# The three parts of B made in a stretch of their own, or chunk by chunk beside the tiles

## The chip, the cores and the metric

The kernel runs on one core of one Trainium2 chip. The core has five engines that run beside each other and meet only at semaphores: TensorE (PE in the profile), VectorE (DVE), ScalarE (ACT), GpSimd (POOL) and SyncE (SP), which here issues most DMAs. The metric is the time of one execution in microseconds (us), lower is better.

## The reference, cut to what matters

The whole program is one layer of a selective-scan convolution block, then an attention layer and a mixture of experts. Only the first part matters here, and of it only what is made ahead of the scan:

```python
xz = x @ w_in
xc, z = jnp.split(xz, 2, axis=-1)
xc = conv3x3_per_channel(xc, conv_w) + conv_b
xa = jax.nn.silu(xc)
x_flat = xa.reshape(b, L, D_INNER)          # b = 4 images, L = 4096 positions, D_INNER = 256
x_dbl = x_flat @ w_xproj                    # 8 + 16 + 16 columns
dts, Bp, Cp = jnp.split(x_dbl, [DT_RANK, DT_RANK + D_STATE], axis=-1)
dts = dts @ w_dt                            # delta, later softplus(dts + b_dt)
...
h = h * dA + (d_i * u_i)[..., None] * b_i[:, None, :]   # the scan: uses delta, delta*u and B of each position
```

The kernel feeds the products of the scan to TensorE in bfloat16. To lose no accuracy it keeps B, and delta times u as well, as a sum of three bfloat16 parts: the first is the value rounded to bfloat16, the second is what is left rounded again, and the third is what is then left.

## The kernel before, in words

The program has five phases, one after the other. The change touches only phase 1, the function project_and_convolve, which lasts from the start to 1335 us and goes through the 4 images one by one. Per image it does this:

1. VectorE makes the statistics and the normalised image; TensorE projects it (8 chunks of 512 positions for each half of the channels, and 32 tiles of 128 positions for the gate), and ScalarE moves the results out of PSUM.
2. VectorE convolves three quarters of the data tap by tap, TensorE the last quarter as matmuls with diagonal weights, and ScalarE applies silu and makes a reversed copy.
3. The stretch of B. TensorE computes x_dbl in 8 chunks of 512 positions (line 589). ScalarE copies each chunk out of PSUM into xd (line 426) and at once makes the first bfloat16 part of its 16 rows of B (line 429, b_lead); VectorE subtracts it (line 506, b_rest); ScalarE rounds what is left to the second part (line 421, b_middle, b_mid); VectorE subtracts that (line 502) and copies the result to the third part (line 503, b_last). SyncE stores the three parts with three DMAs per chunk (line 346). The parts lie in bpart, which has two slots, so line 429 of chunk k waits until the DMAs of chunk k-2 have landed (semaphores b_out0 and b_out1).
4. The stretch of tiles. The 4096 positions are 32 tiles of 128, in 8 portions of 4 (PARTS, PART_TILES; one portion is also 512 positions, as many as a chunk of B). For each portion TensorE makes delta (line 614, into dl), VectorE adds the bias (line 537) and goes through softplus with ScalarE (lines 540, 446, 544, 545, 451, 549, 550), and SyncE stores delta (line 368). For each tile TensorE turns xa and xr into up (lines 600, 604); VectorE makes skip (line 516) and du = delta times u (line 520); ScalarE rounds du to its first part (line 436); GpSimd subtracts it (line 382); ScalarE rounds what is left (line 439); VectorE makes the third part (line 523); SyncE stores all three with one DMA of 768 KB (line 357), and skip after every second tile (line 361).

Every engine has its own fixed order of instructions, written out in the code. The portions are interleaved: while the tiles of portion q-1 are worked on, delta of portion q is made. Line 523 of a tile stands two tiles behind its line 520 (LAG=2), du and dp have three slots (R=3), skip has two slots of two tiles. So line 436 of tile j waits for the landing of the drive DMA of tile j-3, and line 516 of every second tile for the landing of a skip DMA of two pairs before. SyncE takes its queue in order: a wait at its head holds every DMA behind it.

GpSimd has nothing in phase 1 but a memset and line 382. A Count is a semaphore with the number of increments that it gets per image; wait(engine, count, image, n) waits for the n-th increment of that image.

Of the kernel before, what the change touches and what calls it, by code (L numbers as in the profile page):

```python
# [254 lines left out]
CHUNK=512; CHUNKS=TOK//CHUNK  # L255
# [24 lines left out]
def project_and_convolve(nc, d):  # L280

    with ExitStack() as ctx:
# [3 lines left out]
        def count(name,per,step=1): return Count(sem(name),per,step)  # L286
# [22 lines left out]
        u_full=count("u_full",TILES); u_taken=count("u_taken",TILES)  # L309
        norm=count("norm",CHUNKS+5+CHUNKS); std_ready=count("std_ready",1)  # L310
        conv=count("conv",3*TAPS); silus=count("silus",3); turned=count("turned",2)
        b_lead=count("b_lead",CHUNKS); b_rest=count("b_rest",CHUNKS); b_mid=count("b_mid",CHUNKS); b_last=count("b_last",2*CHUNKS)
        b_out=[count(f"b_out{n}",CHUNKS//2*3,16) for n in range(2)]; c_out=count("c_out",2,16)
        v_steps=count("v_steps",PARTS*5); e_ready=count("e_ready",PARTS); l_ready=count("l_ready",PARTS)
        delta_out=[count(f"delta_out{n}",PARTS,16) for n in range(2)]
# [7 lines left out]
        def wait(eng,c,image,n): eng.wait_ge(c.sem,c.at(image,n))  # L323
# [7 lines left out]
        def _(sp):  # L331
# [5 lines left out]
            drive_d=d["drive"].rearrange("(g b) x -> g b x",b=BATCH)  # L337
            x_in.inc(sp.dma_start(xn[:,:], d["x_t"][0]))
            def store_image(b,last):
                for k in range(CHUNKS):  # L340

                    wait(sp,b_last,b,2*(k+1))
                    row=0
                    for i,terms in enumerate((3,2,1)):
                        n=2*terms
                        b_out[k%2].inc(sp.dma_start(bterm[b,:,row:row+n,k*CHUNK:(k+1)*CHUNK], bpart[B_ROW:B_ROW+16,k%2,i,:].unsqueeze(1).broadcast_to((16,n,CHUNK))))
                        row+=n
# [14 lines left out]
                for q in range(PARTS+1):  # L362

                    for j in range(max(0,(q-1)*PART_TILES-LAG),q*PART_TILES-LAG): store_tile(j)
                    if q<PARTS:
                        wait(sp,v_steps,b,5*q+5)
                        for h in range(2):
                            delta_out[q%2].inc(sp.dma_start(delta_d[h,b,q*PART_TILES*TILE*DH:(q+1)*PART_TILES*TILE*DH].rearrange("(j t e) -> t j e",t=TILE,e=DH), delta[:,q%2,:,h*DH:(h+1)*DH]))
# [5 lines left out]
        @block.gpsimd  # L374
        def _(pool):
            pool.memset(padded[:,:,:],0.0).then_inc(borders,1)
            res.credit(pool)
            with pool.Fori(0,BATCH) as b:
                for j in range(TILES):

                    wait(pool,hi,b,j+1)
                    res.inc(pool.tensor_tensor(du[:,j%R,:],du[:,j%R,:],dp[:,j%R,0,:],ALU.subtract))  # L382

        @block.scalar
        def _(act):
            for c in (mm_taken,std_ready,silus,turned,e_ready,l_ready,hi,mid,b_lead,b_mid,gate_ready,*gate_out): c.credit(act)
            act.wait_ge(w_ld,16*len(loads)); act.wait_ge(borders,1)
            with act.Fori(0,BATCH) as b:
# [35 lines left out]
                for k in range(CHUNKS):  # L424
                    wait(act,mm_full,b,XD+k+1)
                    mm_taken.inc(act.activation(xd[:,k*CHUNK:(k+1)*CHUNK],mm[(XD+k)%2][0:XD_ROWS,:],ACT.Copy))

                    wait(act,mm_taken,b,XD+k+1); wait(act,b_out[k%2],b,3*(k//2))
                    b_lead.inc(act.activation(bpart[B_ROW:B_ROW+16,k%2,0,:],xd[B_ROW:B_ROW+16,k*CHUNK:(k+1)*CHUNK],ACT.Copy))
                    if k: b_middle(k-1)  # L430
                b_middle(CHUNKS-1)
                def lead(j):

                    wait(act,u_taken,b,j+1)
# [8 lines left out]
                for q in range(PARTS+1):  # L443
                    if q<PARTS:
                        wait(act,v_steps,b,5*q+1)
                        e_ready.inc(act.activation(ex[:,:],ex[:,:],ACT.Exp))
                    if q:
                        for j in range((q-1)*PART_TILES,(q-1)*PART_TILES+2): parts(j)
                    if q<PARTS:
                        wait(act,v_steps,b,5*q+3)  # L450
                        l_ready.inc(act.activation(ln[:,:],ln[:,:],ACT.Ln))
                    if q:
                        for j in range((q-1)*PART_TILES+2,q*PART_TILES): parts(j)
                middle(TILES-1)

        @block.vector
        def _(dve):
            for c in (norm,dl_taken,conv,b_rest,b_last,v_steps,u_taken,dp_ready,skip_ready): c.credit(dve)
            dve.wait_ge(w_ld,16*len(loads))
            for t in range(TAPS):  # L460
                dve.tensor_scalar(tapdiag[:,t,:],ident[:,:],conv_w[:,1,t:t+1],None,ALU.mult).then_inc(setup,1)
# [2 lines left out]
            with dve.Fori(0,BATCH) as b:  # L464
# [30 lines left out]
                for t in range(TAPS):  # L495
                    for r in range(2): tap(0,r,t,2*t+r-1)
                for t in range(TAPS): tap(1,1,t,2*TAPS+t)
                def b_finish(k):

                    rest=bres[B_ROW:B_ROW+16,k%2,:]  # L500
                    wait(dve,b_mid,b,k+1)
                    b_last.link(dve,b,dve.tensor_tensor(rest,rest,bpart[B_ROW:B_ROW+16,k%2,1,:],ALU.subtract))
                    b_last.inc(dve.tensor_copy(bpart[B_ROW:B_ROW+16,k%2,2,:],rest))
                for k in range(CHUNKS):
                    wait(dve,b_lead,b,k+1); wait(dve,b_last,b,2*(k-1))
                    b_rest.inc(dve.tensor_tensor(bres[B_ROW:B_ROW+16,k%2,:],xd[B_ROW:B_ROW+16,k*CHUNK:(k+1)*CHUNK],bpart[B_ROW:B_ROW+16,k%2,0,:],ALU.subtract))
                    if k: b_finish(k-1)
                b_finish(CHUNKS-1)
                def take_tile(j):
                    n=j%R  # L510
                    u=up[j%2][:,:].rearrange("p (h k e) -> p h k e",h=2,k=DIRS)
# [37 lines left out]
                        v_steps.link(dve,b,dve.scalar_tensor_tensor(out=ln[:,:],in0=flat,scalar=0.0,in1=ln[:,:],op0=ALU.max,op1=ALU.add))  # L549
                        v_steps.link(dve,b,dve.tensor_tensor(flat,ln[:,:],ex[:,:],ALU.subtract))  # L550
                for j in range(TILES-LAG,TILES): last_part(j)
                for c in (norm,dl_taken,conv,b_rest,b_last,v_steps,u_taken,dp_ready,skip_ready): c.done()

        @block.tensor
        def _(pe):
# [713 lines left out]
```

## Time and profile before

| | us |
|---|---|
| median of 3 runs | 7422.96 (7421.13 to 7425.88) |
| the profiled execution: its own time | 7420.09 |
| its span, first to last instruction | 7418.3 |
| busy in the span: PE, DVE, ACT, POOL | 6124.6, 5871.9, 4709.6, 3420.8 |

Phase 1 is the first seven of the 40 slices of the page. In the first image the stretch of B begins at 108.04 us, where ScalarE copies the first chunk, and VectorE comes to the first addition of delta at 150.33 us. The tiles of that image end at 341 us.

A row of a timeline gives start, duration, engine, line and operation, what is written and read, how many instructions were merged in the row, and in brackets how long the engine had stood idle and what ended it. SPq and ACTq are the instruction queues of SyncE and ScalarE, whose rows show the issuing of a DMA and not its flight. Where a row merges several instructions, its duration reaches from the first's start to the last's end.

### The profile page before, as it was taken

To read this page: it belongs to the slowest core of one execution; us is meant where nothing else is said; L and a number is where in the kernel's file an instruction comes from. 1 tells how busy PE (TensorE), PEld (TensorE's weight loads), DVE (VectorE), ACT (ScalarE), POOL (GpSimd) and SP (SyncE) were. 2 spreads that over 40 slices of the span, in tenths; PEclk is the share of its full clock that TensorE was granted. 3 is DMA by queue.
4 is the path that set the end of the run, shared out by engine and by line. 5 is a ranking of instruction groups with operands and counts; after the bars stand their busy time and mean duration, and the time that the engine had idled before them with its cause. 6 is when DMAs were issued, how large, how long until landed. Compare 5 with 4: busy or idle time off the path is not lost. (4 is left out here: it accounts for less than half of the span.)

```text
span 7418.3 us, 307134 instructions
## 1 busy us (share of the span) xinstructions
PE 6124.6 (83%) x108086; PEld 3407.8 (46%) x108086; DVE 5871.9 (79%) x17280; ACT 4709.6 (63%) x15714; POOL 3420.8 (46%) x2161
## 2 busy tenths in 40 slices
PE   6877878688888888888888888885559898898878
PEld 3433434355555555555555555554443333333444
DVE  6768677799999999999999999995646565666766
ACT  3544545699999999999999999992113333332000
POOL 0312213566666666666666666663442122223555
PEclk8576675799999999999999999997779999998887
DMA  2434434677777777777777777778970000000000
GB/s 77 166 102 149 117 112 149 161 147 149 148 148 148 148 147 149 147 148 147 149 148 148 148 147 148 147 148 209 260 196 12 15 13 14 18 11 24 26 27 26
DMA packets 708086, 869.76 MB, mean 117 GB/s; under 512 B 149648, under 2 KB 583712, under 8 KB 682528
## 3 DMA queue, kind: packets, MB, share of 16 engines
q1 hardware_dynamic: 690464, 850.66, 52.2%
q10 hardware_dynamic: 17408, 16.78, 0.6%
q8 instruction: 69, 1.13, 0.1%
q14 instruction: 145, 1.19, 0.1%
HBM read 615.58 MB, written 251.66 MB: 117 GB/s over the span
## 5 line engine op out<-in xcount | busy, mean ns | idle before, releaser
L204 DVE TENSOR_TENSOR ss_state<-ss_decay,ss_state 128x172 f32<-128x172 f32 (+1 forms) x12288 | 3340.9, 335 | 244.2 <-ACT ss_hcopy L165 146.9
L242 PE MATMUL ss_state<-ss_drive,ss_bdiag 128*32 128x172 bf16 (+1 forms) x49152 | 2991.2, 249 | 465.5 <-DVE ss_state L204 307.0
L165 ACT ACTIVATE ss_hcopy<-ss_state 128x172 f32<-128x172 f32 x12285 | 3138.4, 312 | 124.8 <-DVE ss_state L204 32.9
L242 PEld LDWEIGHTS ss_state<-ss_drive,ss_bdiag 128*32 128x32 bf16 x49152 | 1268.9, 93 | 1756.7 <-DVE ss_state L204 999.6
L230 PE MATMUL ss_y<-ss_hcopy,ss_cdiag 128*32 128x86 f32 (+1 forms) x49152 | 1978.3, 237 | 5.0 <-issue 5.0
L147 POOL TENSOR_TENSOR ss_decay<-ss_delta,ss_neg_a 128x1024 f32<-128x1024 f32 x512 | 1212.8, 2369 | 1294.3 <-DMA ss_delta<-scratch_delta 1033.2
L230 PEld LDWEIGHTS ss_y<-ss_hcopy,ss_cdiag 128*32 128x32 f32 x49152 | 1186.4, 108 | 26.8 <-issue 5.7
L132 POOL TENSOR_TENSOR ss_bdiag<-ss_bstream,ss_bmask 48x1024 bf16<-48x1024 bf16 x512 | 966.3, 1887 | 132.6 <-DMA ss_bstream<-scratch_bterm 84.3
L160 ACT ACTIVATE ss_decay<-ss_decay 128x256 f32<-128x256 f32 x2048 | 835.4, 408 | 15.9 <-POOL ss_decay L147 15.9
L382 POOL TENSOR_TENSOR pc_du<-pc_du,pc_dp 128x1024 f32<-128x1024 f32 x128 | 293.0, 2291 | 1026.6 <-ACT pc_dp L436 1026.6
L881 POOL TENSOR_TENSOR at_ev<-at_v,at_er 128x1024 f32<-128x1024 f32 x128 | 241.3, 1895 | 627.6 <-DVE at_er L937 309.4
L900 ACT ACTIVATE at_v<-at_vb 128x1024 f32<-128x1024 f32 x128 | 131.0, 1023 | 423.7 <-PE at_vb L1006 423.4
L1180 PE MATMUL ex_eb<-ex_ew,ex_tt 128*128 128x512 f32 x512 | 308.3, 758 | 59.6 <-DVE ex_pr L1152 59.5
L436 ACT ACTIVATE pc_dp<-pc_du 128x1024 bf16<-128x1024 f32 x128 | 136.9, 1069 | 264.8 <-DMA scratch_drive<-pc_dp 182.1
L195 DVE COPY ss_ysb<-ss_y 128x128 f32<-128x128 f32 x1024 | 288.4, 282 | 1.8 <-PE ss_y L230 1.8
L1013 PE MATMUL at_wb<-at_ev,at_upto 128*128 128x512 f32 x512 | 250.6, 612 | 37.1 <-POOL at_ev L881 37.1
L1013 PE MATMUL at_wb<-at_ev,at_beyond 128*128 128x512 f32 x512 | 246.7, 604 | 33.5 <-DVE at_wr L946 33.5
L1006 PE MATMUL at_vb<-at_wv,at_tt 128*128 128x512 f32 x512 | 254.4, 621 | 9.9 <-ACT at_v L900 9.9
L992 PE MATMUL at_kb<-at_tt,at_wk 128*128 128x512 f32 x512 | 250.9, 629 | 10.6 <-ACT at_tt L890 8.5
L946 DVE TENSOR_TENSOR at_wr<-at_wb,at_er 128x1024 f32<-128x1024 f32 x128 | 156.3, 1221 | 125.7 <-PE at_wb L1013 124.7
L1089 POOL TENSOR_TENSOR ex_pr<-ex_pr 128x512 f32<-128x512 f32 x128 | 161.8, 1264 | 198.6 <-DVE ex_pr L1152 198.5
L950 DVE TENSOR_REDUCE at_mean<-at_wr 128x128 f32<-128x1024 f32 x128 | 244.7, 1912 | 2.8
(185 smaller groups left out, 6944.4 us busy)
## 6 DMA issues: line engine op xcount, KB each, us to landing
ss_delta<-scratch_delta SPq DMA_DIRECT2D x512, 512.0 KB, 8.2
scratch_drive<-pc_dp SPq DMA_DIRECT2D x128, 768.0 KB, 3.8
ss_drive<-scratch_drive SPq DMA_DIRECT2D x512, 192.0 KB
ss_drive<-scratch_drive SPq DMA_DIRECT2D x512, 128.0 KB
scratch_y<-ss_ysb SPq DMA_DIRECT2D x1024, 64.0 KB
ss_drive<-scratch_drive SPq DMA_DIRECT2D x512, 64.0 KB
md_ys<-scratch_y SPq DMA_DIRECT2D x128, 256.0 KB, 4.4
md_ys<-scratch_y SPq DMA_DIRECT2D x256, 128.0 KB, 4.0
```

The source lines that it names most:

```text
L132: pool.tensor_tensor(bdiag[0:TROWS,q],src,m,ALU.mult).then_inc(bd_ready,1)
L147: pool.tensor_tensor(steps(decay),steps(delta),neg_a[:,:].unsqueeze(1).broadcast_to((128,BLK,DH)),ALU.mult).then_inc(scaled,1)
L160: act.activation(d,d,ACT.Exp,scale=DECAY_SCALE).then_inc(decay_ready,1)
L165: act.activation(flat(hcopy[:,c,(s-1)%HRING,:],c),flat(state[c][(s-1)%2],c),ACT.Copy).then_inc(copied[c],1)
L195: dve.tensor_copy(ysb[:,n,k*w:(k+1)*w],ybank[n][:,k*w:(k+1)*w]).then_inc(y_ready,1)
L204: op=dve.tensor_tensor(split(state[c][s%2],c),a,split(state[c][(s-1)%2],c),ALU.mult)
L230: op=pe.matmul(of_chunk(ybank[b%2][r*COLS:(r+1)*COLS,:],c)[:,k,:],cdiag[:,b%2,at0:at0+COLS],split(hcopy[:,c,(m*QUAD+r)%HRING,:],c)[:,k,:], ...
L242: op=pe.matmul(split(state[c][s%2][rows,:],c),bdiag[:,q,t].rearrange("p n g -> p (n g)")[:,rows],of_chunk(drive[:,q,t*DIRS*DH:(t+1)*DIRS*D ...
L382: res.inc(pool.tensor_tensor(du[:,j%R,:],du[:,j%R,:],dp[:,j%R,0,:],ALU.subtract))
L1006: ins=pe.matmul(vb[:,n*512:(n+1)*512],tt[:,g%2,i*TILE:(i+1)*TILE],wv[:,n*512:(n+1)*512],start=True,stop=True)
L1013: ins=pe.matmul(wb[:,n*512:(n+1)*512],(upto,beyond)[part][:,:],ev[:,j%2,n*512:(n+1)*512],start=(j==0 and part==0),stop=True,skip_group_che ...
L1180: ins=pe.matmul(eb_[j%2][:,n*512:(n+1)*512],tt[:,g%2,i*TILE:(i+1)*TILE],ew[:,n*512:(n+1)*512],start=True,stop=True)
```

## The change

The part of step 3 that makes and stores the parts of B leaves that stretch. There ScalarE now only copies the 8 chunks. The rest is done once per portion in the stretch of tiles: ScalarE makes the first part of chunk q after portion q-1's tiles (b_first), and the second part of chunk q-1 just before that (b_middle). Both subtractions go from VectorE to GpSimd: b_residue(0) ahead of the first tile, then b_finish(k) and b_residue(k+1) behind the subtraction of the last tile of portion k. The second subtraction writes the bfloat16 part itself, so the copy of line 503 is gone. SyncE stores chunk q-1 behind the first two tiles of that portion and ahead of delta of portion q.

```diff
-                for k in range(CHUNKS):
-                    wait(sp,b_last,b,2*(k+1))
+                def store_b(k):
+                    wait(sp,b_last,b,k+1)
...
                     for j in range(max(0,(q-1)*PART_TILES-LAG),q*PART_TILES-LAG): store_tile(j)
+                    if q: store_b(q-1)
                     if q<PARTS:
...
         @block.gpsimd
+                def b_residue(k):
+                    wait(pool,res,b,res.n); wait(pool,b_last,b,k); wait(pool,b_lead,b,k+1)
+                    b_rest.inc(pool.tensor_tensor(bres[...],xd[...],bpart[...0...],ALU.subtract))
+                    wait(pool,b_rest,b,k+1)
+                def b_finish(k):
+                    wait(pool,res,b,res.n); wait(pool,b_mid,b,k+1)
+                    b_last.inc(pool.tensor_tensor(bpart[...2...],bres[...],bpart[...1...],ALU.subtract))
+                    wait(pool,b_last,b,k+1)
+                b_residue(0)
                 for j in range(TILES):
                     wait(pool,hi,b,j+1)
                     res.inc(pool.tensor_tensor(du[:,j%R,:],du[:,j%R,:],dp[:,j%R,0,:],ALU.subtract))
+                    if j%PART_TILES==PART_TILES-1:
+                        b_finish(j//PART_TILES)
+                        if j+1<TILES: b_residue(j//PART_TILES+1)
...
         @block.scalar
                     mm_taken.inc(act.activation(xd[:,k*CHUNK:(k+1)*CHUNK],mm[(XD+k)%2][0:XD_ROWS,:],ACT.Copy))
-
+                def b_first(k):
                     wait(act,mm_taken,b,XD+k+1); wait(act,b_out[k%2],b,3*(k//2))
                     b_lead.inc(act.activation(bpart[...0...],xd[...],ACT.Copy))
-                    if k: b_middle(k-1)
-                b_middle(CHUNKS-1)
...
                         for j in range((q-1)*PART_TILES+2,q*PART_TILES): parts(j)
+                        b_middle(q-1)
+                    if q<PARTS: b_first(q)
...
         @block.vector
-                def b_finish(k):
-                    wait(dve,b_mid,b,k+1)
-                    b_last.link(dve,b,dve.tensor_tensor(rest,rest,bpart[...1...],ALU.subtract))
-                    b_last.inc(dve.tensor_copy(bpart[...2...],rest))
-                for k in range(CHUNKS):
-                    wait(dve,b_lead,b,k+1); wait(dve,b_last,b,2*(k-1))
-                    b_rest.inc(dve.tensor_tensor(bres[...],xd[...],bpart[...0...],ALU.subtract))
-                    if k: b_finish(k-1)
-                b_finish(CHUNKS-1)
```

On ScalarE, in the stretch of B, these rows stood after the first copy of a chunk (pc_xd is the chunk, pc_bpart its parts, pc_bres what is left after the first):

```order
L426 ACTIVATE pc_xd<-pc_mm 80x512
L429 ACTIVATE pc_bpart<-pc_xd 16x512
L323 ISA
L421 ACTIVATE pc_bpart<-pc_bres 16x512
L323 REGISTER_ALU
L426 ACTIVATE pc_xd<-pc_mm 80x512
```

Now the copies of the chunks follow each other, and behind the last of them stand the exponential and logarithm of the first portion; the first part of chunk 0 comes after these:

```order
L439 ACTIVATE pc_xd<-pc_mm 80x512
L323 REGISTER_ALU
L439 ACTIVATE pc_xd<-pc_mm 80x512
L323 ISA
L457 ACT_TABLE_LOAD
L457 ACTIVATE pc_ex<-pc_ex 128x1024
L323 REGISTER_ALU
L462 ACT_TABLE_LOAD
L462 ACTIVATE pc_ln<-pc_ln 128x1024
L323 REGISTER_ALU
L442 ACTIVATE pc_bpart<-pc_xd 16x512
```

All work on the parts has left the space between the copies. On SyncE's queue, at the end of each portion, this now stands behind the skip store of a pair of tiles, where before the two stores of delta followed directly:

```order
L360 DMA scratch_skip<-pc_skip 128x2x256
L323 ISA
L345 ISA
L345 DMA scratch_bterm<-pc_bpart 16x6x512
L345 ISA
L345 DMA scratch_bterm<-pc_bpart 16x4x512
L345 ISA
L345 DMA scratch_bterm<-pc_bpart 16x2x512
L323 REGISTER_ALU
L368 ISA
L368 DMA scratch_delta<-pc_delta 128x4x128
```

Three DMAs, and a wait ahead of the first, moved in front of the delta stores and so in front of the drive stores of the portion's last two tiles. On GpSimd, where before the subtractions of the tiles followed each other, two small ones now stand behind every fourth:

```order
L391 TENSOR_TENSOR pc_du<-pc_du,pc_dp 128x1024
L385 TENSOR_TENSOR pc_bpart<-pc_bres,pc_bpart 16x512
L323 REGISTER_ALU
L381 TENSOR_TENSOR pc_bres<-pc_xd,pc_bpart 16x512
L323 REGISTER_ALU
L391 TENSOR_TENSOR pc_du<-pc_du,pc_dp 128x1024
```

The next tile's subtraction moved behind both of them.

## Rows read from the trace of the kernel before

**Rows 1.** Waits of VectorE from 0 to 1400 us: total us, times, longest

```profile
DVE pc_bres L506 <- ACT pc_bpart L429: 190.5, 32, 21.8
DVE pc_skip L516 <- DMA scratch_skip<-pc_skip: 103.6, 40, 6.7
```

**Rows 2.** Waits of ScalarE from 0 to 1400 us

```profile
ACT pc_bpart L429 <- DMA scratch_bterm<-pc_bpart: 99.6, 24, 4.8
```

**Rows 3.** Timeline of ScalarE, first image, stretch of B

```profile
108.04 0.57 ACT L426 ACTIVATE pc_xd<-pc_mm 80x512 f32<-80x512 f32 x1
...
122.10 0.63 ACT L429 ACTIVATE pc_bpart<-pc_xd 16x512 bf16<-16x512 f32 x1 [4.27 <-DMA scratch_bterm<-pc_bpart]
...
128.17 0.63 ACT L429 ACTIVATE pc_bpart<-pc_xd 16x512 bf16<-16x512 f32 x1 [4.30 <-DMA scratch_bterm<-pc_bpart]
```

**Rows 4.** Timeline of TensorE, first image, stretch of B (four matmul rows a chunk)

```profile
108.67 7.95 PE L589 MATMUL pc_mm<-pc_xa,pc_w_x 128*80 128x512 f32 x12 [6.24 <-ACT pc_xd L426]
117.88 1.94 PE L589 MATMUL pc_mm<-pc_xa,pc_w_x 128*80 128x512 f32 x4 [1.26 <-ACT pc_xd L426]
123.92 3.53 PE L589 MATMUL pc_mm<-pc_xa,pc_w_x 128*80 128x512 f32 x4 [4.09 <-ACT pc_xd L426]
...
132.70 3.77 PE L614 MATMUL pc_dl<-pc_w_dt,pc_xd 8*128 8x256 f32 x8
```

**Rows 5.** Timeline of TensorE, second image: the same delta matmuls

```profile
465.57 1.99 PE L614 MATMUL pc_dl<-pc_w_dt,pc_xd 8*128 8x256 f32 x8
```

**Rows 6.** Busy time by window: PE, PEld, DVE, ACT, POOL, PEclk, DMA share, GB/s

```profile
66.00:94.00 28.00, 28.00 (x66) 12.28 (x65) 23.35 (x11) 2.06 (x3) 0.00 (x0) 1.00 0.03 9
108.70:113.40 4.70, 4.70 (x6) 1.59 (x7) 2.38 (x4) 2.96 (x5) 0.00 (x0) 0.50 0.00 0
113.40:116.60 3.20, 3.20 (x7) 0.76 (x5) 0.00 (x0) 0.54 (x2) 0.00 (x0) 0.92 0.52 62
112.60:118.00 5.40, 4.14 (x9) 1.14 (x8) 1.19 (x2) 2.14 (x4) 0.00 (x0) 0.88 0.32 38
186.00:188.00 2.00, 2.00 (x11) 1.11 (x10) 2.00 (x2) 0.00 (x0) 1.00 (x1) 0.50 1.00 349
```

**Rows 7.** Timeline of VectorE, first image, start of the tiles

```profile
150.33 1.29 DVE L537 TENSOR_TENSOR pc_delta<-pc_dl,pc_b_dt 128x512 f32<-128x512 f32 x2
```

**Rows 8.** Groups of instructions from 0 to 1500 us: busy, mean ns

```profile
L382 POOL TENSOR_TENSOR pc_du<-pc_du,pc_dp 128x1024 f32<-128x1024 f32 x128 | 293.0, 2291 | 1026.6 <-ACT pc_dp L436 1026.6
L139 POOL TENSOR_TENSOR ss_cdiag<-ss_call,ss_cmask 128x128 f32<-128x128 f32 x10 | 4.1, 408 | 0.0
L506 DVE TENSOR_TENSOR pc_bres<-pc_xd,pc_bpart 16x512 f32<-16x512 f32 x32 | 21.8, 681 | 190.5 <-ACT pc_bpart L429 190.5
```

**Rows 9.** Timeline of all engines, first image, from the last tile of portion 0

```profile
178.47 2.65 POOL L382 TENSOR_TENSOR pc_du<-pc_du,pc_dp 128x1024 f32<-128x1024 f32 x1 [2.83 <-ACT pc_dp L436]
179.28 1.16 SPq L368 DMA_DIRECT2D scratch_delta<-pc_delta  x2
180.72 1.49 DVE L540 SCALAR_TENSOR_TENSOR pc_ex<-pc_delta 128x1024 f32<-128x1024 f32 x1
182.24 1.09 ACT L446 ACTIVATE pc_ex<-pc_ex 128x1024 f32<-128x1024 f32 x1 [1.59 <-DVE pc_ex L540]
183.59 1.21 DVE L523 TENSOR_TENSOR pc_dp<-pc_du,pc_dp 128x1024 bf16<-128x1024 f32 x1
184.85 2.16 POOL L382 TENSOR_TENSOR pc_du<-pc_du,pc_dp 128x1024 f32<-128x1024 f32 x1 [3.72 <-ACT pc_dp L436]
184.96 3.67 SPq L357 DMA_DIRECT2D scratch_drive<-pc_dp  x2
186.19 1.90 DVE L523 TENSOR_TENSOR pc_dp<-pc_du,pc_dp 128x1024 bf16<-128x1024 f32 x1
192.79 0.42 DVE L516 TENSOR_TENSOR pc_skip<-pc_up,pc_d 128x256 f32<-128x256 f32 x1 [2.83 <-DMA scratch_skip<-pc_skip]
```

**Rows 10.** Timeline of SyncE's queue, first image, one chunk of B

```profile
112.58 1.39 SPq L346 DMA_DIRECT2D scratch_bterm<-pc_bpart  x3
```

More of the change, by code:

```diff
@@ L311, in project_and_convolve @@
         conv=count("conv",3*TAPS); silus=count("silus",3); turned=count("turned",2)
-        b_lead=count("b_lead",CHUNKS); b_rest=count("b_rest",CHUNKS); b_mid=count("b_mid",CHUNKS); b_last=count("b_last",2*CHUNKS)
+        b_lead=count("b_lead",CHUNKS); b_rest=count("b_rest",CHUNKS); b_mid=count("b_mid",CHUNKS); b_last=count("b_last",CHUNKS)
         b_out=[count(f"b_out{n}",CHUNKS//2*3,16) for n in range(2)]; c_out=count("c_out",2,16)
@@ L376, in _ @@
             pool.memset(padded[:,:,:],0.0).then_inc(borders,1)
-            res.credit(pool)
+            for c in (res,b_rest,b_last): c.credit(pool)
             with pool.Fori(0,BATCH) as b:
+                def b_residue(k):
+                    wait(pool,res,b,res.n); wait(pool,b_last,b,k); wait(pool,b_lead,b,k+1)
+                    b_rest.inc(pool.tensor_tensor(bres[B_ROW:B_ROW+16,k%2,:],xd[B_ROW:B_ROW+16,k*CHUNK:(k+1)*CHUNK],bpart[B_ROW:B_ROW+16,k%2,0,:],ALU.subtract))
+                    wait(pool,b_rest,b,k+1)
+                def b_finish(k):
+                    wait(pool,res,b,res.n); wait(pool,b_mid,b,k+1)
+                    b_last.inc(pool.tensor_tensor(bpart[B_ROW:B_ROW+16,k%2,2,:],bres[B_ROW:B_ROW+16,k%2,:],bpart[B_ROW:B_ROW+16,k%2,1,:],ALU.subtract))
+                    wait(pool,b_last,b,k+1)
+                b_residue(0)
                 for j in range(TILES):
@@ L382, in _ @@
                     res.inc(pool.tensor_tensor(du[:,j%R,:],du[:,j%R,:],dp[:,j%R,0,:],ALU.subtract))
+                    if j%PART_TILES==PART_TILES-1:
+                        b_finish(j//PART_TILES)
+                        if j+1<TILES: b_residue(j//PART_TILES+1)
+                for c in (res,b_rest,b_last): c.done()
         @block.scalar
@@ L457, in _ @@
         def _(dve):
-            for c in (norm,dl_taken,conv,b_rest,b_last,v_steps,u_taken,dp_ready,skip_ready): c.credit(dve)
+            for c in (norm,dl_taken,conv,v_steps,u_taken,dp_ready,skip_ready): c.credit(dve)
             dve.wait_ge(w_ld,16*len(loads))
@@ L497, in _ @@
                 for t in range(TAPS): tap(1,1,t,2*TAPS+t)
-                def b_finish(k):
-                    rest=bres[B_ROW:B_ROW+16,k%2,:]
-                    wait(dve,b_mid,b,k+1)
-                    b_last.link(dve,b,dve.tensor_tensor(rest,rest,bpart[B_ROW:B_ROW+16,k%2,1,:],ALU.subtract))
-                    b_last.inc(dve.tensor_copy(bpart[B_ROW:B_ROW+16,k%2,2,:],rest))
-                for k in range(CHUNKS):
-                    wait(dve,b_lead,b,k+1); wait(dve,b_last,b,2*(k-1))
-                    b_rest.inc(dve.tensor_tensor(bres[B_ROW:B_ROW+16,k%2,:],xd[B_ROW:B_ROW+16,k*CHUNK:(k+1)*CHUNK],bpart[B_ROW:B_ROW+16,k%2,0,:],ALU.subtract))
-                    if k: b_finish(k-1)
-                b_finish(CHUNKS-1)
                 def take_tile(j):
@@ L551, in _ @@
                 for j in range(TILES-LAG,TILES): last_part(j)
-                for c in (norm,dl_taken,conv,b_rest,b_last,v_steps,u_taken,dp_ready,skip_ready): c.done()
+                for c in (norm,dl_taken,conv,v_steps,u_taken,dp_ready,skip_ready): c.done()
         @block.tensor
```

## The prediction, on record before the result

> **What bounds the kernel now.** I first read the waits of VectorE over phase 1, because it is the busiest engine there. Its longest wait is for the first part of B: 190.5 us over 32 chunks [rows 1]. Some of this passes behind the convolution; the rest is the stretch of B. Then I asked what holds ScalarE, which VectorE waits for. Line 429 waits 99.6 us for the landing of the stores of B, in 24 of the 32 chunks (those from the third on in each image) [rows 2]. So the stretch goes at the pace of a ring with two slots: about 6.1 us a chunk, 4.3 of them idle [rows 3]. TensorE shows the same. It makes a chunk in 1.94 us or 3.53 us and then stands, since ScalarE has not emptied the bank [rows 4]. No engine is busy there; the stretch costs what the trip of the stores costs.
>
> The stretch of tiles has another limit. VectorE waits in all 103.6 us for landings of skip [rows 1]. At the end of a portion one sees the chain: GpSimd's subtraction ends at 187.01, line 523 at 188.09, SyncE issues drive and skip, and line 516 goes on at 192.79 when skip has landed [rows 9]. What delays this chain lengthens the kernel. What ends ahead of it is free.
>
> **What goes.** Chunks 0 and 1 are ready in the banks when ScalarE comes at 108.04 [rows 3]; TensorE starts chunk 2 at 108.67. In before it already makes chunks 2, 3 and 4 without a stop, to 108.67 + 7.95 = 116.62 [rows 4]. After the change nothing stops it later: a copy takes 0.57 us [rows 3], less than a chunk of matmuls at either clock. So the end of the stretch is TensorE's own work: three more chunks, the two delta matmul pairs behind them, which in before passed during the stretch, and the additions of line 537.
>
> The term depends on TensorE's clock. The granted clock is 0.50 (1.2 GHz) up to about 113.4, after TensorE had stood idle, and 0.92 in the following window, nearly all at 2.4 GHz [rows 6]. In before it falls back after the pauses, which is why the chunk at 123.92 takes 3.53 us and not 1.94 [rows 4]. In 28 us of unbroken convolution it stays at 1.00 [rows 6]. I take the high level for the three chunks and for delta: 3 x 1.94 = 5.8; delta 1.99 as in the second image [rows 5]; the last addition, half of 1.29, 0.65 [rows 7]. 116.62 + 5.8 + 2.0 + 0.65 = 125.1, against 150.33 + 1.29 = 151.62 [rows 7]. That is 26.5 us an image. At the low level throughout it is 6 chunks x 3.6 (3.53, rounded up for the start of a chunk) + 3.77 + 0.65 = 26.0, ending at 134.7: 16.9 us. The other images have the same pattern. Over 4 images: 106 us at the high level, 68 at the low.
>
> **What comes, in the tiles.** ScalarE gets lines 429 and 421 once a portion, 0.63 us each by the first of them [rows 3], 1.26 us together. They stand ahead of an exponential for which ScalarE had waited 1.59 us [rows 9]: hidden, with 0.33 us to spare. If that cover went, at most 1.26 us a portion would show. VectorE loses its three operations; they stood in the stretch already counted.
>
> GpSimd gets two subtractions of 16x512 a portion. No row shows one. Between 408 ns for 128 columns and 2291 for 1024 [rows 8] a straight line gives 408 + 384 x 1883/896 = 1215 ns at 512 columns. Bounds: VectorE's 0.68 us for the same shape from below, 2.29 from above [rows 8]; I take 1.2, since the number of columns and not of partitions sets GpSimd's duration if the line holds. Its gap between the last subtraction of a portion and the next is 3.72 us, from 181.12 to 184.85 [rows 9]. 2 x 1.2 and the waits between them fit if nothing disturbs them. But something does: VectorE and GpSimd hinder each other. Line 523 takes 1.21 us alone and 1.90 when a GpSimd subtraction runs until 187.01; it ends 1.08 after that, so it had stood still [rows 9]. Line 540, at 180.72 and with 1.49 us for as many columns as line 523's 1.21, had waited for the subtraction before it as well. The first new subtraction will meet line 540, and the second perhaps line 523 at 183.59. I see b_finish end at about 183.2, b_residue at 184.5: the next subtraction moves by 0 to 0.4 us.
>
> SyncE gets a wait and three issues of B, 1.39 us [rows 10]. Queued behind them are delta's two (1.16 us) and the drive of the portion's third tile, issued at 184.96 [rows 9]. 183.2 + 1.4 + 1.2 = 185.8, so that drive goes 0.8 us later. The next drive follows line 523 at 188.09 and is issued by 184.96 + 3.67 = 188.63 [rows 9], skip behind it; by then the queue is empty again. The DMA engines: a chunk of B takes 5.40 x 0.32 = 1.7 us of all sixteen [rows 6]. At 349 GB/s [rows 6] delta's 512 KB take 1.5 and a drive's 768 KB 2.3 us. In before the engines were empty before each drive; now B, delta and the two drives follow almost without gap from 184.2, and skip should land at 193.2 to 193.5 and not 192.79. Together I take 0.5 us a portion (bounds 0 and 2.5: the latter if all 1.7 us of B and 0.8 us of late issue showed). There are 7 such places an image, 28 in all: 14 us.
>
> At the start of the tiles b_residue(0) meets lines 549 and 550, at the end b_finish(7) meets line 523: each 0 to 1.2, I take 0.6, so 1.2 us an image, 5 us. At the end of the phase the stores of the last chunk of B stand ahead of the last two drives: 1.7 us, rounded to 2. Nothing else of the trip of B's stores comes back: a slot is used again two portions later, some 40 us.
>
> **The sum.** -106 + 14 + 5 + 2 = -85. The profiled execution took 7420.1, the median of the runs is 2.9 above it: 7420.1 - 85 + 2.9 = 7338.
>
> GpSimd is the slower engine for this work: line 382 does 1024 columns in 2.29 us, VectorE 512 in 0.68 [rows 8]. The Trainium skill says under "GPSIMD Engine Reference" (Engine selection) not to put elementwise operations with two inputs there, as they are about twice as slow; the trace agrees. It weighs nothing here, where GpSimd was idle and VectorE is relieved. The same page (Specifications) says that GpSimd shares its SBUF interfaces with VectorE, which collides with instructions of two SBUF inputs; 1.21 against 1.90 us above agrees. Taken to its end this rule is the second rival below.
>
> **The rivals.**
> 1. TensorE's clock stays low, or falls again, in the last chunks. For it: within one stretch of before a chunk took 1.94 and then 3.53 us, and at 132.70 the delta matmuls took 3.77 and not 1.99 us [rows 4, 5]. Against it: each fall there follows a pause. Then -68 + 21 = -47: 7376.
> 2. Every new subtraction holds VectorE for its whole length. 64 x 1.2 = 77 us in place of my 19: -106 + 77 + 2 = -27, 7396. Speaks against it that lines 516, 520 and 537 read PSUM and run in that gap too, and that VectorE waits 2.83 us for skip at every second pair [rows 9].
> 3. Slower than before: SyncE stands at b_last. The wait holds delta, two drives and skip; ScalarE then waits for a free slot of dp, gives GpSimd its next tile later, and b_last of the next portion is late again. It decides when it costs more than (106 - 7)/28 = 3.5 us a portion; as SyncE has 188.1 - 185.8 = 2.3 us in hand, b_last would have to come at about 189 and not 183.2. It would take subtractions of 3 us and more each. At 4.5 us a portion: -106 + 126 + 7 = +27, 7450.
> 4. The stretch does not shrink, because something other than the stores paces it. ScalarE's 4.3 us of idle time a chunk end with the landing, and no other wait is in it. I give it almost nothing.
>
> **Chances.** My forecast 0.70, rival 1 0.15, rival 2 0.10, rival 3 0.03, no change 0.02. The low end is the full 106 us with 2 of costs, 7422.96 - 104 = 7319, and a little for chunks 3 and 4, where the clock might rise sooner: 7315. The high end covers rival 1 with a dearer portion (+0.5 x 28 = 14): 7390. 0.2% is 15 us, about what can be told from no change. Faster 0.95, same 0.02, slower 0.03.
>
> **What would show it.** In the profile after, line 589 should show six chunks without a pause from 108.67 to about 122.5, at 1.94 us each from the third on, then the delta matmuls, and line 537 at about 124. The wait of 99.6 us for the stores of B should be gone. GpSimd's new lines should take 1.2 us, 2 where VectorE interferes. The stretch of tiles, 150 to 341 in before, should grow by 4 to 6 us an image; the four images should each be some 21 us shorter and everything behind phase 1 the same. I would be wrong if the chunks take 3.6 us to the end, if line 516 waits over 1 us longer at each fourth tile, or if SyncE shows long waits for b_last with drives issued late.

## The result and the profile after

The changed kernel takes 7346.66 us (median of 4 runs, 7342.56 to 7351.09); the kernel before, with a further run beside these, takes 7422.05 (4 runs, 7413.36 to 7425.88). The ratio is 0.990, with a 95% interval of 0.9883 to 0.9917. That is 75 us faster, where 85 were forecast. The profiled execution took 7342.56 us; its span is 7340.8 us, 77.5 below the span before, and the table below adds up to that.

To see where the time went I cut phase 1 of each image in two at one instruction that both kernels have: the first pass of VectorE's exponent argument (`pc_ex<-pc_delta`, line 540 before, 542 after). The front runs from the first statistics of an image to there, the tiles from there to the next image's statistics (in the last image to the end of the last third part, line 523 or 525). All are read from the timelines of VectorE.

| us, sum of 4 images | before | after | difference | forecast |
|---|---|---|---|---|
| fronts | 558.9 | 445.8 | -113.1 | -106 |
| tiles | 758.2 | 792.5 | +34.3 | +19 |
| end of the tiles to the first VectorE instruction of phase 2 | 8.1 | 10.2 | +2.1 | +2 |
| everything behind | 6080.2 | 6079.3 | -0.9 | 0 |

Each term has the sign that was forecast. The front gave 7 us more than forecast and the tiles cost 15 us more, nearly twice their term.

The front first. This is the timeline of the kernel after, first image, ScalarE, TensorE and VectorE in the stretch that was the stretch of B:

```profile
108.65 1.06 ACT L439 ACTIVATE pc_xd<-pc_mm 80x512 f32<-80x512 f32 x2
109.28 12.85 PE L591 MATMUL pc_mm<-pc_xa,pc_w_x 128*80 128x512 f32 x24 [7.64 <-ACT pc_xd L439]
...
120.45 0.59 ACT L439 ACTIVATE pc_xd<-pc_mm 80x512 f32<-80x512 f32 x1 [1.12 <-PE pc_mm L591]
122.06 3.90 PE L616 MATMUL pc_dl<-pc_w_dt,pc_xd 8*128 8x256 f32 x16
122.16 0.59 ACT L439 ACTIVATE pc_xd<-pc_mm 80x512 f32<-80x512 f32 x1 [1.12 <-PE pc_mm L591]
...
123.22 0.69 DVE L539 TENSOR_TENSOR pc_delta<-pc_dl,pc_b_dt 128x512 f32<-128x512 f32 x1 [33.52 <-PE pc_dl L616]
124.08 0.69 DVE L539 TENSOR_TENSOR pc_delta<-pc_dl,pc_b_dt 128x512 f32<-128x512 f32 x1 [0.17 <-PE pc_dl L616]
```

All 24 matmul rows of the six last chunks stand in one row without a pause, 12.8 us, where [rows 4] show pieces with waits between them. Now ScalarE waits 1.12 us for each of the last chunks, and TensorE no longer for ScalarE: TensorE is the bound of this stretch. The second addition of delta ends at 124.77; before it was 151.62 [rows 7]. That the wait for the stores was the cause is shown by an experiment below, before_8slots.

The longest waits from 0 to 1320 us, after (total us, times, longest):

```profile
DVE pc_delta L539 <- PE pc_dl L616: 132.5, 8, 34.2
DVE pc_skip L518 <- DMA scratch_skip<-pc_skip: 117.4, 35, 7.2
```

The first takes the place of the 190.5 us for the first part of B [rows 1] and still holds the last of the convolution. The 99.6 us for the landing of the stores of B [rows 2] are gone. The wait for skip grew from 103.6 [rows 1] to 117.4 us.

GpSimd and the line that suffers, from 0 to 1400 us (busy us, mean ns of one, idle before):

```profile
L391 POOL TENSOR_TENSOR pc_du<-pc_du,pc_dp 128x1024 f32<-128x1024 f32 x128 | 306.7, 2398 | 344.1 <-ACT pc_dp L447 344.1
L525 DVE TENSOR_TENSOR pc_dp<-pc_du,pc_dp 128x1024 bf16<-128x1024 f32 x128 | 224.2, 1752 | 10.9 <-ACT pc_dp L450 10.7
L385 POOL TENSOR_TENSOR pc_bpart<-pc_bres,pc_bpart 16x512 bf16<-16x512 f32 x32 | 61.1, 1911 | 2.5
L381 POOL TENSOR_TENSOR pc_bres<-pc_xd,pc_bpart 16x512 f32<-16x512 f32 x32 | 38.7, 1209 | 488.9 <-ACT pc_bpart L442 482.0 <-POOL pc_bpart L385 6.9
```

The new subtractions take 1.21 us (381) and 1.91 (385), as forecast. But the tile's own subtraction rose from 2291 ns [rows 8] to 2398.

The end of portion 0 on all engines but TensorE, after, which answers to [rows 9]:

```profile
152.49 2.65 POOL L391 TENSOR_TENSOR pc_du<-pc_du,pc_dp 128x1024 f32<-128x1024 f32 x1 [2.86 <-ACT pc_dp L447]
154.73 1.50 DVE L542 SCALAR_TENSOR_TENSOR pc_ex<-pc_delta 128x1024 f32<-128x1024 f32 x1
155.22 2.04 POOL L385 TENSOR_TENSOR pc_bpart<-pc_bres,pc_bpart 16x512 bf16<-16x512 f32 x1
156.26 1.09 ACT L457 ACTIVATE pc_ex<-pc_ex 128x1024 f32<-128x1024 f32 x1 [0.41 <-DVE pc_ex L542]
157.42 1.37 SPq L345 DMA_DIRECT2D scratch_bterm<-pc_bpart  x3
157.50 1.17 POOL L381 TENSOR_TENSOR pc_bres<-pc_xd,pc_bpart 16x512 f32<-16x512 f32 x1 [0.24 <-POOL pc_bpart L385]
157.61 2.14 DVE L525 TENSOR_TENSOR pc_dp<-pc_du,pc_dp 128x1024 bf16<-128x1024 f32 x1
158.87 2.90 POOL L391 TENSOR_TENSOR pc_du<-pc_du,pc_dp 128x1024 f32<-128x1024 f32 x1 [0.20 <-ACT pc_dp L447]
159.05 0.96 SPq L368 DMA_DIRECT2D scratch_delta<-pc_delta  x2
160.32 3.08 SPq L356 DMA_DIRECT2D scratch_drive<-pc_dp  x2
161.14 1.70 DVE L525 TENSOR_TENSOR pc_dp<-pc_du,pc_dp 128x1024 bf16<-128x1024 f32 x1
...
165.23 1.07 ACT L447 ACTIVATE pc_dp<-pc_du 128x1024 bf16<-128x1024 f32 x1 [5.48 <-DMA scratch_drive<-pc_dp]
168.07 0.42 DVE L518 TENSOR_TENSOR pc_skip<-pc_up,pc_d 128x256 f32<-128x256 f32 x1 [3.36 <-DMA scratch_skip<-pc_skip]
```

Count both from the exponent argument (180.72 before, 154.73 after). Two things differ from the forecast. First, GpSimd: its next tile starts at +4.14 (before +4.13), so not late at all, but takes 2.90 us and not 2.16 and ends at +7.04 instead of +6.29. It meets a line 525 that had been held by line 381 and itself takes 2.14 us instead of 1.21. Second, SyncE: the stores of delta, which went out at -1.44 before, now follow B at +4.32, and the first of the two drives goes at +5.59 instead of +4.24. VectorE goes on with skip at +13.34 instead of +12.07.

What lies behind the last number can be seen in the DMA engines. Windows after (their length, busy us in the window of PE, PEld, DVE, ACT, POOL; then PEclk, DMA share, GB/s), the last chunks of x_dbl and the time between B's stores and the next skip:

```profile
115.30:122.00 6.70, 6.70 (x16) 2.10 (x14) 0.00 (x0) 2.37 (x4) 0.00 (x0) 1.00 0.01 4
160.00:167.00 7.00, 7.00 (x35) 3.72 (x34) 4.68 (x5) 1.77 (x2) 2.39 (x2) 0.50 1.02 325
```

For seven microseconds the sixteen DMA engines had no gap (share 1.02; it can pass 1 because the whole time of a packet is counted where the packet begins). Before, the same seven microseconds, counted from the exponent argument, had a share of 0.74:

```profile
186.00:193.00 7.00, 7.00 (x35) 3.73 (x34) 4.13 (x5) 4.31 (x4) 3.17 (x2) 0.50 0.74 257
```

The first row of after, 115.30 to 122.00, is the clock in the chunks: 1.00, which is 2.4 GHz.

VectorE's own time says how much each of the two is worth, because in the tiles either one of its instructions runs or it stands (an instruction that is held counts as running). Over the four stretches its instructions take 641.5 us after and 619.1 before, 22.4 more; it stands 151.0 us and not 139.0, 12.0 more. Nearly all of the 22.4 is in the third part of du, which is line 523 before and line 525 after (224.2 us above):

```profile
L523 DVE TENSOR_TENSOR pc_dp<-pc_du,pc_dp 128x1024 bf16<-128x1024 f32 x128 | 203.9, 1593 | 11.8 <-ACT pc_dp L439 11.6
```

The 12.0 go with the wait for skip, which grew by 13.8.

So at this result two explanations stood for the 34 us in the tiles. In theory D it is the queue and the DMA engines: B's stores push delta and the drives together. In theory P it is that GpSimd and VectorE hold each other up, as if at a port that both share: the added subtractions lengthen VectorE's and GpSimd's own work. For the gain in front there were two more: S, that the trip of the stores through two slots alone set the pace, and W, that the work on the parts did.

### The profile page after: what moved, and what is told of

Read it like the earlier page. It is cut to its first block and busy times, and to the rows that moved or that the text cites. A ratio compares the mean times of both kernels' runs of the same rounds, so it can differ in the third digit from the quotient of the medians.

```text
span 7340.8 us, 307138 instructions
## 1 busy us (share of the span) xinstructions
PE 6118.5 (83%) x108086; PEld 3402.1 (46%) x108086; DVE 5845.2 (80%) x17184; ACT 4717.9 (64%) x15714; POOL 3536.6 (48%) x2225
## 3 DMA queue, kind: packets, MB, share of 16 engines
q14 instruction: 149, 1.21, 0.1%
## 5 line engine op out<-in xcount | busy, mean ns | idle before, releaser
L447 ACT ACTIVATE pc_dp<-pc_du 128x1024 bf16<-128x1024 f32 x128 | 136.7, 1068 | 291.8 <-DMA scratch_drive<-pc_dp 245.0
L381 POOL TENSOR_TENSOR pc_bres<-pc_xd,pc_bpart 16x512 f32<-16x512 f32 x32 | 38.7, 1209 | 488.9 <-ACT pc_bpart L442 482.0
```

## The experiments

Every kernel was profiled once and read at the same cuts. The ratios come from four executions beside seven of the kernel before (median 7419.36 us); the kernels with one run ran beside the kernel before at 7414.19 us, and the one called both beside the seven. "After" is the changed kernel; the metric is the sum of the four stretches of tiles, 758.2 us before and 792.5 after.

| kernel | fronts | tiles | VectorE runs in them | it stands | of that, for skip | time, us |
|---|---|---|---|---|---|---|
| before | 558.9 | 758.2 | 619.1 | 139.0 | 103.6 | 7422.05 |
| after | 445.8 | 792.5 | 641.5 | 151.0 | 117.4 | 7346.66 |
| delta_first | 448.2 | 777.0 | 641.3 | 135.7 | 102.2 | 7328.68 (one run) |
| store_later | 449.4 | 777.9 | 641.2 | 136.7 | 103.2 | 7338.35 (one run) |
| small_stores | not comparable | 783.6 | 639.8 | 143.8 | 110.0 | 7356.12 (one run, with a fill ahead) |
| short_sub | 453.4 | 763.4 | 618.1 | 145.3 | 109.1 | 7322.11 (one run) |
| both | 446.8 | 756.1 | 617.8 | 138.3 | 103.0 | 7302.42 (one run) |
| before_8slots | 459.3 | 756.3 | 618.8 | 137.5 | 103.5 | 7321.52, ratio 0.9871 (0.9855 to 0.9888) |
| mid_portion | 450.7 | 773.2 | 629.7 | 143.5 | 101.3 | 7324.43, ratio 0.9872 (0.9856 to 0.9889) |
| vector_mid | 442.8 | 767.2 | 697.6 | 69.5 | 34.8 | 7307.00, ratio 0.9853 (0.9836 to 0.9869) |

The whole fronts differ by some 10 us between kernels that do the same work there (442.8 to 453.4), nearly all of it ahead of ScalarE's first copy of a chunk. Counted from that copy, the four images together take 63.6 to 65.7 us in all kernels that have left the parts out of the stretch, 78.1 in before_8slots and 174.3 before.

### delta_first: delta ahead of B in SyncE's queue

```diff
-                    if q: store_b(q-1)
                     if q<PARTS:
...
+                    if q: store_b(q-1)
```

> The changed kernel, with one thing else: on SyncE's queue the two stores of delta stand ahead of the three stores of B, not behind them. Measured by the stretch of tiles of an image, from VectorE's first exponent argument (line 542, portion 0) to the next image's statistics: 190.5 us before, 199.1 after (second image). Theory D (the stores of B, and the delta that waits behind them, fill the DMA engines when the drives and skip of the last two tiles want them): delta's 1.5 us leave the jam, so the stretch falls by about 4 to 6 us an image, to 193 to 195. Theory P (GpSimd's two subtractions hold VectorE and are held by it, and this delays the next subtraction): nothing changes, 198.5 to 199.5.

Measured: 777.0, so 15.5 us less (194.9 us in the second image, as theory D wanted). The rows of the two stores of delta, of B, of the drives and VectorE's next skip, at the place shown of after:

```profile
153.18 1.16 SPq L367 DMA_DIRECT2D scratch_delta<-pc_delta  x2
...
157.31 1.37 SPq L345 DMA_DIRECT2D scratch_bterm<-pc_bpart  x3
...
159.83 3.50 SPq L356 DMA_DIRECT2D scratch_drive<-pc_dp  x2
...
167.49 0.42 DVE L518 TENSOR_TENSOR pc_skip<-pc_up,pc_d 128x256 f32<-128x256 f32 x1 [2.87 <-DMA scratch_skip<-pc_skip]
```

Delta goes out at -1.44 again, as before the change, and skip comes at +12.87 (exponent argument at 154.62). Nothing was changed in the amount of work or of data; only two stores that had been ready no longer stand behind a wait that is not theirs. VectorE's instructions take as long as in after (641.3 us); the whole gain is in its waits, and the wait for skip is back where it was before the change:

```profile
DVE pc_skip L518 <- DMA scratch_skip<-pc_skip: 102.2, 33, 6.3
```

Theory D holds for nearly half of the 34 us.

### store_later: B's stores behind the portion's last two tiles

```diff
-                    for j in range(...): store_tile(j)
-                    if q: store_b(q-1)
+                    for j in range(...):
+                        store_tile(j)
+                        if q>1 and j==(q-1)*PART_TILES-1: store_b(q-2)
...
+                store_b(PARTS-1)
```

> The changed kernel with the stores of B of a portion moved behind the drive and skip stores of that portion's last two tiles, where the DMA engines are idle before the next drive. Delta is stored as early as before the change. Theory D: nearly all of the addition goes, the stretch of tiles falls from 199.1 to 191 to 193 us. Theory P: it falls by less than 2 us, to 197 to 199.

Measured: 777.9 (195.9 in the second image). That is neither theory's forecast, 191 to 193 or 197 to 199. It takes B's stores away from this place altogether, and is worth no more than delta_first. In both the wait for skip (103.2 and 102.2 us) is no longer than before the change, so where B's stores stand costs something only when delta waits behind them.

### small_stores: a sixteenth of the bytes of B

```diff
-  sp.dma_start(bterm[..., k*CHUNK:(k+1)*CHUNK], bpart[...,i,:]...)
+  sp.dma_start(bterm[..., k*CHUNK:k*CHUNK+32],  bpart[...,i,0:32]...)
```

The kernel stores 32 of each 512 columns, and fills the array once with zeros ahead of phase 1, so its whole time can't be compared.

> The changed kernel with the three stores of B of each chunk carrying 32 columns of 512 (the rest of B in memory is zero, filled once in the first image by 48 DMAs while SyncE's queue has nothing to do). The subtractions, the waits and the number of DMAs are those of the changed kernel; only the 1.7 us of DMA time a chunk go. Theory D: the stretch of tiles falls from 199.1 to 193 to 195 us in the second to fourth image. Theory P: it stays at 198 to 199.

Measured: 783.6, 8.9 us less, and 197.1 us in the second and third image: between what D wanted (193 to 195) and what P wanted (198 to 199). 7.2 of the 8.9 are in VectorE's waits. The bytes of B are a part, and the smaller one, of theory D: the order matters more (15.5) than the volume.

### short_sub: the subtractions of B over 16 columns

```diff
-  pool.tensor_tensor(bres[...,k%2,:], xd[...,k*CHUNK:(k+1)*CHUNK], bpart[...,0,:], ALU.subtract)
+  pool.tensor_tensor(bres[...,k%2,0:16], xd[...,k*CHUNK:k*CHUNK+16], bpart[...,0,0:16], ALU.subtract)
```

The same in b_finish; the second and third part of B are left out but for 16 columns of each chunk. The order and the waits stay.

> The changed kernel with both GpSimd subtractions of B over 16 columns and not 512 (so the other columns of the second and third part of B are not computed). GpSimd and VectorE then hardly meet over them. Theory P: nearly the whole addition goes, the stretch of tiles falls from 199.1 to 191 to 192 us. Theory D: the stores of B still stand ahead of delta, the drives and skip, only that b_last comes about 3 us earlier because the subtraction ends earlier; that takes part of the jam away, 193 to 196.

Measured: 763.4, 29.1 us less, and 190.7 us in the second image, about what theory P wanted (191 to 192). Of the 29.1, 23.4 are VectorE's instructions, which last as long as before the change (618.1 us; the third part of du, now line 528, 1594 ns against 1593), and 5.7 are shorter waits. Three rows of the groups of this kernel, and the same place in its timeline:

```profile
L528 DVE TENSOR_TENSOR pc_dp<-pc_du,pc_dp 128x1024 bf16<-128x1024 f32 x128 | 204.1, 1594 | 11.5 <-ACT pc_dp L453 11.4
L388 POOL TENSOR_TENSOR pc_bpart<-pc_bres,pc_bpart 16x16 bf16<-16x16 f32 x32 | 31.0, 969 | 2.5
L384 POOL TENSOR_TENSOR pc_bres<-pc_xd,pc_bpart 16x16 f32<-16x16 f32 x32 | 8.2, 257 | 495.9 <-ACT pc_bpart L445 489.1 <-POOL pc_bpart L388 6.9
```

```profile
154.20 1.49 DVE L545 SCALAR_TENSOR_TENSOR pc_ex<-pc_delta 128x1024 f32<-128x1024 f32 x1
154.69 1.07 POOL L388 TENSOR_TENSOR pc_bpart<-pc_bres,pc_bpart 16x16 bf16<-16x16 f32 x1
155.93 1.37 SPq L345 DMA_DIRECT2D scratch_bterm<-pc_bpart  x3
156.01 0.21 POOL L384 TENSOR_TENSOR pc_bres<-pc_xd,pc_bpart 16x16 f32<-16x16 f32 x1 [0.24 <-POOL pc_bpart L388]
...
157.08 1.21 DVE L528 TENSOR_TENSOR pc_dp<-pc_du,pc_dp 128x1024 bf16<-128x1024 f32 x1
```

The subtraction of 16 columns takes 0.21 us alone and 1.07 when line 545 runs: it ends at 155.76, just behind that line's end at 155.69. So GpSimd waits for VectorE too, here until the other's instruction ends. Line 528 takes its 1.21 us again, since nothing of GpSimd runs when it begins.

The Trainium skill says in "SBUF — State Buffer" (Summary: rules for kernel authors) that where VectorE's instruction has two SBUF inputs and GpSimd's reads SBUF, the second one to issue is blocked until the first has finished. The trace agrees, with 0.21 against 1.07 us on one side and, for the third part of du in after, 1.21 against 2.14 on the other.

But the kernel does not test theory P alone. B's stores go here at +1.73, where after has +2.69, and delta right behind them at +3.35 and not +4.32. Short subtractions also mend the queue; that is where the 5.7 us of waits come from.

### both: short_sub and delta_first together

> The changed kernel with delta stored ahead of B (as delta_first) and the GpSimd subtractions over 16 columns (as short_sub; the other columns of the second and third part are not computed). delta_first took 15.5 us off the sum of tiles of 792.5, short_sub 29.2. If the two causes were additive, nothing of the 34.3 us would be left: 758 or less. If they are one chain (the late subtraction makes the store late, and the store delays delta and the drives), short_sub has already taken most of delta_first's part: 759 to 762.

Measured: 756.1, which is 36.4 us less than after and 2.0 less than before. By the expectation's own line (758 or less) the two causes add up; yet with the parts alone at 15.5 and 29.1 the sum would be 44.6. VectorE's balance tells both apart. Its instructions are 23.7 us shorter, as in short_sub, and delta_first gave nothing of that: this part is the holding alone. Its waits are 12.7 us shorter, where delta_first alone gave 15.3 and short_sub 5.7: here the two are links of one chain, for an earlier subtraction makes earlier stores, and these free delta earlier. With both, the wait for skip is 103.0 us, as before the change, and nothing is left of the 34 us: some 22 of them were held instructions, some 12 the queue.

### before_8slots: the old order with eight slots for the parts of B

```diff
+        def part(k,i):          # chunks 0, 1 in bpart, 2 to 7 in the three slots of dp
+            if k<2: return bpart[B_ROW:B_ROW+16,k,i,:]
+            return dp[B_ROW:B_ROW+16,(k-2)//2,i,(k%2)*CHUNK:(k%2+1)*CHUNK]
...
-   wait(act,b_out[k%2],b,3*(k//2))
+   wait(act,b_out[k%2],b,0)
...
+   if j==0:
+       for n in range(2): wait(act,b_out[n],b,CHUNKS//2*3)
```

Nothing is moved here: it is the kernel before, with the parts of chunks 2 to 7 in dp, which is idle at that time. The first tile waits until all these stores have landed.

> The kernel before, with its order of instructions, and only eight places for the parts of B in an image: the two of bpart and six in dp, which is idle in that stretch. So no copy waits for the landing of a store of the same image. Nothing is left out or moved. Theory S (the trip of the stores alone paces the stretch of B): the chunks come at TensorE's pace, ScalarE's 1.85 us and VectorE's 1.77 us a chunk hide behind 1.94, VectorE comes to delta about 24 us earlier in each image, tiles stay at 758 in sum: time 95 us below before. Rival W (the work on the parts paces it, so that it had to be moved): under 30 us gained.

Measured: 7321.52 us, ratio 0.9871: 98 us below before, where theory S wanted 95. The timeline of its stretch of B, first image:

```profile
109.06 12.83 PE L595 MATMUL pc_mm<-pc_xa,pc_w_x 128*80 128x512 f32 x24 [7.64 <-ACT pc_xd L429]
...
126.08 0.42 DVE L509 CAST pc_dp<-pc_bres 16x512 bf16<-16x512 f32 x1
126.53 1.29 DVE L543 TENSOR_TENSOR pc_delta<-pc_dl,pc_b_dt 128x512 f32<-128x512 f32 x2
```

TensorE's six chunks take 12.83 us, as in after, though ScalarE and VectorE do all their work between them. Theory S holds: the trip of the stores through two slots was the pace, not the work. The fronts are 13.5 us longer than in after, 3.4 an image; that is the tail of the last chunk's parts on VectorE, the last of them begun at 126.08, which stands ahead of line 543. The tiles are 36.2 us shorter. So the change's gain comes from the wait that is gone; moving the work on top of that gains another 13.5 us in front and costs 36.2 in the tiles.

### mid_portion: the subtractions on GpSimd in the middle of a portion

```diff
-                    if j%PART_TILES==PART_TILES-1:
+                    if j%PART_TILES==1:
                         b_finish(j//PART_TILES)
-                        if j+1<TILES: b_residue(j//PART_TILES+1)
+                        if j+PART_TILES<TILES: b_residue(j//PART_TILES+1)
```

ScalarE's two roundings move behind the portion's first two tiles, and SyncE's stores of B ahead of its third.

> The changed kernel with all work on the parts of B moved from the end of a portion to its middle: ScalarE's two copies, GpSimd's two subtractions and SyncE's three stores follow the second tile of the portion, where VectorE stands about 3 us for the landing of skip and the DMA engines are idle for about 4 us. Nothing is left out. If the addition of 34 us in the tiles comes from meeting VectorE's two-input instructions (P) and from standing ahead of delta and drives (D), both are gone: sum of the four stretches of tiles 758 to 765 (758.2 before, 792.5 changed), time 7415 - 106 + 5, about 7315 beside a kernel before of 7415 to 7422. If it comes from the amount of work itself, wherever it stands, it stays at 785 to 792 and the time at that of the changed kernel.

Measured: 773.2, outside the 758 to 765 that was wanted if P and D were both gone, and below the 785 to 792 of work that costs wherever it stands. The time is 95 us below the kernel before, where about 101 were expected. Its groups show what was right, and one place what was not:

```profile
L386 POOL TENSOR_TENSOR pc_bpart<-pc_bres,pc_bpart 16x512 bf16<-16x512 f32 x32 | 40.2, 1257 | 2.5
```

```profile
215.05 1.45 DVE L527 TENSOR_TENSOR pc_dp<-pc_du,pc_dp 128x1024 bf16<-128x1024 f32 x1
...
215.66 1.88 POOL L382 TENSOR_TENSOR pc_bres<-pc_xd,pc_bpart 16x512 f32<-16x512 f32 x1 [0.24 <-POOL pc_bpart L386]
...
218.04 2.15 POOL L392 TENSOR_TENSOR pc_du<-pc_du,pc_dp 128x1024 f32<-128x1024 f32 x1 [0.50 <-POOL pc_bres L382]
218.44 2.82 DVE L527 TENSOR_TENSOR pc_dp<-pc_du,pc_dp 128x1024 bf16<-128x1024 f32 x1 [0.48 <-ACT pc_dp L451]
```

Line 386 is undisturbed (1257 ns; 1911 in after). But the second subtraction met line 527 and took 1.88 us; the next tile's subtraction had to wait for it, and line 527 behind that was held for 2.82 us. In vector_mid the same line takes 1.96. The distance between exponent arguments here is 24.04 us, against 22.11 in vector_mid. Over all tiles VectorE's instructions take 10.6 us more than before (629.7), 8.5 of them in line 527, and it stands 4.5 us more, none of that for skip (101.3). So theory D's part is gone, and most of the 15.0 us above before is still theory P's. The other places were not followed one by one.

### vector_mid: the subtractions back on VectorE, in its wait for skip

```diff
         @block.sync
+                        if q>1 and j==(q-1)*PART_TILES: store_b(q-2)
                         store_tile(j)
...
         @block.vector
+                    if q: b_residue(q-1)
+                    if q>1: b_finish(q-2)
                     if q: tiles(range((q-1)*PART_TILES+2,q*PART_TILES))
```

VectorE does the two ahead of a portion's last two tiles, and SyncE stores B in front of the tiles that it stores then.

GpSimd has only its tiles again. The rest is as in after.

> The changed kernel with the subtractions of B on VectorE instead of GpSimd, two of about 0.7 us a portion, in the middle of the portion where VectorE waits for skip; the stores of B stand there too, one portion later. Nothing is left out. VectorE's 1.36 us hide in a wait of 2.8 us: sum of tiles 758 to 766, time some 95 to 100 us below before, equal to mid_portion within 5 us. If VectorE's wait for skip is not a cover (because skip lands by when VectorE finished), tiles grow by 1.4 us at 28 places, to 797.

Measured: 7307.00 us, ratio 0.9853 (0.9836 to 0.9869), the fastest kernel that does the whole work; tiles 767.2. That is 1 above the 758 to 766 that was expected; the time is 112 us below before, not 95 to 100, and 17 below mid_portion, not within 5. Of these 17, 8 are in the fronts, which differ by as much without a cause in the change, and 6 in the tiles. VectorE's longest wait but one, and the place in the timeline:

```profile
DVE pc_skip L513 <- DMA scratch_skip<-pc_skip: 34.8, 17, 5.6
```

```profile
164.24 2.19 POOL L384 TENSOR_TENSOR pc_du<-pc_du,pc_dp 128x1024 f32<-128x1024 f32 x1 [2.76 <-ACT pc_dp L436]
164.46 2.52 DVE L502 TENSOR_TENSOR pc_bres<-pc_xd,pc_bpart 16x512 f32<-16x512 f32 x1
```

The wait for skip, 103.6 us before [rows 1], is 34.8 now: VectorE does the subtractions in it. Even here the hold is seen: line 502, 0.68 us of work [rows 8], takes 2.52 because GpSimd had begun its tile 0.22 us earlier. It costs little, since VectorE would have stood waiting for skip: in the tiles it runs 78.5 us more than before and stands 69.5 us less, so 9.0 show.

## Why the prediction was nearly right, point by point

**The stretch of B.** Right, and a little small: 26.5 us an image were forecast, 28.3 came. In the first image the six chunks took 12.78 us (109.28 to 122.06), not 13.75. The copies of ScalarE at 120.45 and 122.16 say why for most of it: in an unbroken row a chunk takes 1.71 us, where I had put the 1.94 of [rows 4], a chunk that stands alone and is counted to the end of its last matmul. That is 0.7 of the 1.0 us. ScalarE came to the first copy of a chunk 3.6 us earlier in sum over the four images (in both kernels that moment varies by 2 to 3 us between images), which the change doesn't explain; without it the gain is 109.5 us, 27.4 an image. The reason that I gave, the trip of stores through two slots, is shown by before_8slots.

**ScalarE hidden.** Right: it waits 0.41 us for line 542, where I had left 0.33 of 1.59.

**Durations on GpSimd.** Right: 1.21 and, disturbed, 1.91 us for an assumed 1.2 and 2. b_finish ended 2.53 us after the exponent argument (forecast 183.2, which is +2.5), b_residue at +3.94 (forecast +3.8).

**"The next subtraction moves by 0 to 0.4 us."** The start did not move, but this step failed all the same. I asked only when GpSimd would be free. The hold works both ways: line 381 held line 525 (2.14 us for 1.21), line 525 then stood in front of the next tile's subtraction, and that one took 2.90 us. My sum had no term for VectorE's own instructions being held in each portion.

**"By then the queue is empty again", and 0.5 us a portion.** This is the term that was mis-sized: 14 us over 28 places. At the start of the tiles the first distance between exponent arguments grew by 3.4 us over the four images, and at their end the last two third parts take 3.3 us longer, together 6.7 for a forecast of 5. The rest is (34.3 - 6.7)/28 = 1.0 us a place, twice the 0.5. Rather more than half of it is VectorE's held instructions, for which I had nothing; the rest is the queue. There I had B, delta and the drives in one row and put skip at +12.5 to +12.8 at the place shown; it came at +13.34, with the first drive 1.35 us late where I had 0.8. That delta's 1.5 us of transfer move in among B and the drives I had named, but with 0.5 in all I priced it too low: delta_first, which moves it back, is worth 15.5 us alone. The measured 1.0 lies inside the bounds of 0 to 2.5.

**The total.** 85 us were forecast and 75 came, well inside the range. It is partly luck that it came so close: the front gave 7 us more than its term and the tiles cost 15 us more than theirs.

**End of the phase.** 2.1 us for 2.

**The rivals.** Rival 1 did not come: the clock is 1.00 in the last chunks. Rival 2 was there in part: it has the right mechanism for the larger share of the price, but at 22.4 us of held instructions it is less than a third of its 77, not 1.2 us for each subtraction. Rival 3 stayed away, because b_last comes at +2.53 and not at +8, though a mild form of its chain (late B, and delta and the drives late behind it) is in the 12 us of longer waits. Rival 4 is refuted by the front and by before_8slots.

## What to carry to other kernels

When a stage stands because a transfer must land before its buffer is used again, look first for idle memory to serve as more slots: here it gave 98 us (7419.36 to 7321.52 in that set of runs) without moving any work, against 75 for moving it. When work is moved to an idle engine, check with which instructions of other engines each of its own can hold and be held (here GpSimd's and VectorE's, both reading SBUF), and which finished stores are now queued behind the new wait. Put a wait in a queue behind everything that is already ready: here that alone took 15.5 us off the tiles.

## What the runs showed of the hardware that I had not expected

A GpSimd subtraction of 16x16 takes 0.21 us, and 1.07 us when a VectorE instruction with two SBUF inputs has begun before it; a VectorE instruction of 0.68 us can take 2.52. In these two places the price goes by what is left of the one that began first, not by the size of one's own work. Held instructions pass it on: in mid_portion one 16x512 subtraction ends in a line 527 of 2.82 us.
